# The GRU part of a fused graph network as a node stream and an edge-slot stream, with its residual added on GpSimd

### What is the reference?

```python
h = x @ lin_w.T + lin_b
for i in range(3):
    m = h @ weight[i]
    agg = segment_sum(m[src], dst, num_segments=n)
    h = gru_cell(agg, h)          # r, z: sigmoid of ir + hr, iz + hz; n = tanh(inn + r * hn)
                                  # h = (1 - z) * n + z * h
x = _layernorm(x + h)             # the residual and norm of this part
x = _layernorm(x + gat(x, src, dst))
x = _layernorm(x + edge_conv(x, src, dst, edge_attr_32))
x = _layernorm(x + max_conv_ffn(x, src, dst))
```

### Which lines change?

The seven stages are replaced by five. `prepare_slots` makes lists: for each edge slot its source and destination, whether it continues the run before it (`cont`), and whether it ends its run (`put_t`). `main_chain` runs all three GRU steps for all nodes as if each had no incoming edge, feature-major, in 98 groups of 512 nodes, and stores the states, the normed result and the attention table; in the same stage GpSimd scatters the slot numbers of the last edge of each run into `where` and gathers them back for each edge's source. `compact_gru` runs one step over 50 groups of 512 edge slots: gather the source's state, transpose, a scan that sums each run, gates and update; its slot rows are appended to the node tables, and the third step scatters its rows over those of `main_chain`. The residual of `main_chain` is added on GpSimd. The load of `place_f` moves to the first attention stage. Host-side, `x` is also passed transposed and the edge lists padded.

```diff
+G4 = 4 * P
+GN = NP // G4
+ET = -(-E // (G4 * 10)) * 40
+EP = ET * P
+EG = EP // G4
+EU = 10
+WIDE = 224
+AWAY = 60000
+assert GN % U == 0 and EG % EU == 0 and NP % G4 == 0
...
+def prepare_slots(nc, A, C, where):
+
+
+    with Stage(nc, "slots") as st:
...
+            sp.dma_start(C.cont[:, :], cont_row[0:1, :].partition_broadcast(P)).then_inc(spread, 16)
...
+            dve.tensor_tensor(same[:, :], row[:, :], prv[:, :], ALU.is_equal).then_inc(matched, 1)
+            link = Link(dve, own, 3)
+            link.begin(0)
+            link(dve.tensor_tensor(ends[:, :], dst[:, :], nxt[:, :], ALU.not_equal))
+            link(dve.scalar_tensor_tensor(out=put[:, :], in0=dst[:, :], scalar=-OUTSIDE, in1=ends[:, :], op0=ALU.add, op1=ALU.mult))
+            link(dve.tensor_scalar(C.put_t[:, :], put[:, :], OUTSIDE, None, ALU.add))
...
+def main_chain(nc, C, name, xT_in, h_out, x_out, g_out, where):
...
+            pipeline(sp, GN // U, U, (8, load), (5, store_h(0)), (4, store_h(1)), (1, store_x), (3, store_h(2)), (0, store_g))
...
+                pe.matmul(t1_ps[:, :], C.lin[:, :], xT[j % 7][:, :], start=True, stop=True).then_inc(t1_made, 1)
...
+            def gate(i):
+                def part(k, j):
+                    s = U * k + j
+                    if i == 0:
+                        pe.wait_ge(t1_out, turns1.made("lin", s))
+                    else:
+                        pe.wait_ge(updated[i - 1], s + 1)
+                    h = hT[i][j % 2][:, :]
+                    wait(pe, r_out, gates.free(f"g{i}", s))
+                    pe.matmul(r_ps[:, :], C.whh[:, 0:D], h, start=True, stop=True).then_inc(r_made, 1)
+                    wait(pe, z_out, gates.free(f"g{i}", s))
+                    pe.matmul(z_ps[:, :], C.whh[:, D:2 * D], h, start=True, stop=True).then_inc(z_made, 1)
+                    wait(pe, n_out, cands.free(f"g{i}", s))
+                    pe.matmul(n_ps[cands.bank(f"g{i}", j)][:, :], C.whh[:, 2 * D:3 * D], h, start=True, stop=True).then_inc(n_made, 1)
+                    wait(pe, t0_out, turns0.free(f"h{i}", s))
+                    for a in range(4):
+                        last = pe.transpose(t0_ps[:, a * P:(a + 1) * P], hT[i][j % 2][:, a * P:(a + 1) * P], C.ident[:, :])
+                    last.then_inc(t0_made, 1)
+                return part
+
+            def center(k, j):
+                s = U * k + j
+                pe.wait_ge(joined, s + 1)
+                wait(pe, scaled, s)
+                for a in range(4):
+                    last = pe.matmul(c_ps[:, a * P:(a + 1) * P], hT[3][j % 2][:, a * P:(a + 1) * P], C.center[:, :], start=True, stop=True)
+                last.then_inc(centered, 1)
...
+                for a in range(4):
+                    last = pe.transpose(t1_ps[:, a * P:(a + 1) * P], xn[j % 2][:, a, :], C.ident[:, :])
+                last.then_inc(t1_made, 1)
...
+                    last = pe.matmul((t2_ps, t0_ps)[a // 2][:, (a % 2) * (D + 8):(a % 2 + 1) * (D + 8)],
+                                     x1T[j % 2][:, a * P:(a + 1) * P], C.gat[:, 0, :], start=True, stop=True)
+                last.then_inc(t0_made, 1)
+
+            pipeline(pe, GN // U, U, (6, lin), (5, gate(0)), (4, gate(1)), (3, gate(2)), (2, center), (1, turn), (0, gat))
...
+            def squash(i):
+                def part(k, j):
+                    s, g = U * k + j, f"g{i}"
+                    act.wait_ge(r_made, gates.made(g, s))
+                    wait(act, n_out, cands.free(g, s))
+                    act.activation(r[cands.bank(g, j)][:, :], r_ps[:, :], ACT.Sigmoid, bias=C.col[:, 1:2]).then_inc(r_out, 1)
+                    act.wait_ge(z_made, gates.made(g, s))
+                    wait(act, updated[i], s - 1)
+                    act.activation(z[i][j % 2][:, :], z_ps[:, :], ACT.Sigmoid, bias=C.col[:, 2:3]).then_inc(z_out, 1)
+                    act.wait_ge(t0_made, turns0.made(f"h{i}", s))
+                    wait(act, h_stored[i][j % 2], 16 * (U // 2 * k + j // 2))
+                    act.activation(hn[i][j % 2][:, :, :], t0_ps[:, :].rearrange("p (a d) -> p a d", a=4), ACT.Copy).then_inc(t0_out, 1)
+                    act.wait_ge(n_out, cands.made(g, s))
+                    act.activation(c[i][j % 2][:, :], c[i][j % 2][:, :], ACT.Tanh, bias=C.col[:, 3:4]).then_inc(tanh_out, 1)
+                return part
...
+            pipeline(act, GN // U, U, (6, take), (5, squash(0)), (4, squash(1)), (3, squash(2)), (2, square), (1, copy), (0, put))
...
+                    dve.scalar_tensor_tensor(out=c[i][j % 2][:, :], in0=n_ps[b][:, :], scalar=C.col[:, 4:5], in1=r[b][:, :],
+                                             op0=ALU.add, op1=ALU.mult).then_inc(n_out, 1)
...
+                    link(dve.tensor_tensor(out, h, cc, ALU.subtract))
+                    link(dve.tensor_tensor(out, out, z[i][j % 2][:, :], ALU.mult))
+                    dve.tensor_tensor(out, out, cc, ALU.add).then_inc(updated[i], 1)
...
+            pipeline(dve, GN // U, U, (5, blend(0)), (2, update(2)), (1, scale), (4, blend(1)), (5, update(0)),
+                     (3, blend(2)), (4, update(1)), (2, reduce))
...
+            def root(k, j):
+                s = U * k + j
+                pool.wait_ge(updated[2], s + 1)
+                pool.wait_ge(loaded[j % 7], 16 * (2 * k + j // 7 + 1))
+                pool.sem_inc(issued, 1)
+                pool.tensor_tensor(hT[3][j % 2][:, :], hT[3][j % 2][:, :], xT[j % 7][:, :], ALU.add).then_inc(joined, 1)
+                pool.wait_ge(reduced, s + 1)
+                wait(pool, scaled, s - U + 1)
+                pool.sem_inc(issued, 1)
+                pool.tensor_scalar(rstd[j][:, :], ss[j][:, :], 1.0 / D, EPS, ALU.mult, ALU.add).then_inc(raised, 1)
+                pool.wait_ge(raised, s + 1)
+                pool.tensor_tensor(rstd[j][:, :], rstd[j][:, :], C.minus_half4[:, :], ALU.pow).then_inc(rooted, 1)
+
+            def place(k, j):
+                s = U * k + j
+                wait(pool, put_in[j % 2], 80 * (U // 2 * k + j // 2))
+                pool.tensor_copy(put_id[j % 2][:, :], C.put_t[:, bass.ds(5 * s, 5)])
+                pool.tensor_copy(put_val[j % 2][:, :], C.slot_t[:, bass.ds(5 * s, 5)]).then_inc(listed, 1)
+                pool.wait_ge(listed, s + 1)
+                pool.sem_inc(issued, 1)
+                for i in range(5):
+                    pool.indirect_dma_start(out=where, out_offset=bass.IndirectOffsetOnAxis(ap=put_id[j % 2][:, i:i + 1], axis=0),
+                                            in_=put_val[j % 2][:, i:i + 1], in_offset=None,
+                                            bounds_check=N - 1, oob_is_err=False).then_inc(put_in[j % 2], 16)
+
+            def find(k, j):
+                s = U * (k - 3) + j
+                pool.tensor_copy(src_id[j % 2][:, :], C.src_t[:, bass.ds(4 * s, 4)]).then_inc(listed, 1)
+                pool.wait_ge(listed, 3 * U + s + 1)
+                pool.sem_inc(issued, 1)
+                for i in range(4):
+                    pool.indirect_dma_start(out=src_val[j % 2][:, i:i + 1], out_offset=None, in_=where,
+                                            in_offset=bass.IndirectOffsetOnAxis(ap=src_id[j % 2][:, i:i + 1], axis=0),
+                                            bounds_check=N - 1, oob_is_err=False).then_inc(found, 16)
+                pool.wait_ge(found, 64 * (s + 1))
+                pool.tensor_copy(C.from_t[:, bass.ds(4 * s, 4)], src_val[j % 2][:, :]).then_inc(kept, 1)
...
+def compact_gru(nc, C, name, layer, h_rows, h_in, xc, h_out, rows_out, x=None, x1=None, gtab=None):
...
+            def gather(k, j):
+                s = EU * k + j
+                wait(pool, gathered[j % 5], 64 * uses(k, j, 5))
+                if first:
+                    wait(pool, fetched[j % 5], 64 * uses(k, j, 5))
+                    pool.tensor_copy(xid[j % 5][:, :], C.dst_t[:, bass.ds(4 * s, 4)])
+                pool.tensor_copy(ids[j % 5][:, :], (C.src_t if first else C.from_t)[:, bass.ds(4 * s, 4)]).then_inc(listed, 1)
+                pool.wait_ge(listed, s + 1)
+                wait(pool, turned, s - 4)
+                if first:
+                    wait(pool, x_made, s - 4)
+                pool.sem_inc(issued, 1)
+                for i in range(4):
+                    if first:
+                        pool.indirect_dma_start(out=xg[j % 5][:, i, :], out_offset=None, in_=x,
+                                                in_offset=bass.IndirectOffsetOnAxis(ap=xid[j % 5][:, i:i + 1], axis=0),
+                                                bounds_check=N - 1, oob_is_err=False).then_inc(fetched[j % 5], 16)
+                    pool.indirect_dma_start(out=msg[j % 5][:, i, :], out_offset=None, in_=h_rows,
+                                            in_offset=bass.IndirectOffsetOnAxis(ap=ids[j % 5][:, i:i + 1], axis=0),
+                                            bounds_check=h_rows.shape[0] - 1, oob_is_err=False).then_inc(gathered[j % 5], 16)
...
+            def scatter(k, j):
```

(195 more changed lines are left out.)

386 lines of the change are left out of this document (added).

### What did one profiled run look like?

The page is one execution under the profiler, slowest core; times in us unless marked ns, Lnnn a source line. Parts: engine busy times, 40 slices in busy tenths (PEclk is TensorE's granted clock), DMA queues, the critical chain, the costliest instruction groups (busy, mean ns, idle before and its releaser), DMA issues. The chain is left out here.

```text
span 10751.9 us, 219220 instructions
## 1 busy us (share of the span) xinstructions
PE 7932.7 (74%) x38862; PEld 6084.8 (57%) x39008; DVE 6893.1 (64%) x30907; ACT 4008.4 (37%) x11236; POOL 6982.2 (65%) x7705
## 2 busy tenths in 40 slices
PE   4889998998999866655666640587777765555999
PEld 3766666666666555333454320466666652555898
DVE  3445664665577798768997659643345553566777
ACT  0223432443355433115432117423223332333677
POOL 3356557655777676771476766776578867888454
PEclk5768995997799855568755555579769995777999
DMA  3464443443455422795323876459646663565332
GB/s 101 144 131 113 114 98 102 116 114 92 127 151 153 115 50 57 142 134 150 94 50 85 143 122 204 125 135 132 116 118 159 158 180 98 138 136 130 100 100 92
DMA packets 1525979, 1295.62 MB, mean 121 GB/s; under 512 B 457369, under 2 KB 1448390, under 8 KB 1525197
## 3 DMA queue, kind: packets, MB, share of 16 engines
q1 hardware_dynamic: 1242060, 866.29, 27.2%
q0 software_dynamic: 170752, 318.95, 20.3%
q10 hardware_dynamic: 112896, 107.63, 2.9%
HBM read 811.61 MB, written 482.21 MB: 120 GB/s over the span
## 5 line engine op out<-in xcount | busy, mean ns | idle before, releaser
L925 POOL DMA_INDIRECT G_agg<-table_agg,G_ids x1176 | 1244.3, 1058 | 652.2 <-PE G_t L1136 356.9
L589 PE MATMUL S_acc<-S_msg,S_sel 128*128 128x128 f32 x2000 | 757.0, 481 | 613.5 <-DMA S_msg<-table_ha,S_ids 469.9
L925 POOL DMA_INDIRECT C_agg<-table_agg,C_ids x784 | 915.8, 1168 | 314.6 <-issue 199.7
L925 POOL DMA_INDIRECT M_sm<-table_gsum,M_ids x784 | 857.3, 1094 | 323.2 <-issue 217.4
L589 PEld LDWEIGHTS S_acc<-S_msg,S_sel 128*128 128x128 f32 x2000 | 494.8, 307 | 858.4 <-issue 780.0
L1146 PE MATMUL G_g<-wc,G_hT 128*128 128x384 f32 x2352 | 956.7, 489 | 8.2 <-issue 0.7
L1147 PE MATMUL G_g<-whh,G_hT 128*128 128x384 f32 x2352 | 954.6, 488 | 0.0
L526 POOL DMA_INDIRECT S_msg<-table_ha,S_ids x600 | 600.2, 1000 | 440.4 <-DVE S_ids L510 331.2
L1556 PE MATMUL M_acc<-M_out,ones 128*128 128x256 f32 (+1 forms) x784 | 439.5, 660 | 454.3 <-ACT M_sq L1542 453.7
L717 POOL DMA_INDIRECT A_msg<-table_gtab,A_ids x400 | 404.4, 1011 | 526.0 <-DVE A_idd L746 339.4
L512 DVE TENSOR_SCALAR S_sel<-targets,lists 128x128 f32 (+1 forms) x1000 | 291.7, 292 | 680.9 <-PE S_acc L594 659.3
(11 more groups left out here) (299 smaller groups left out, 25620.9 us busy)
## 6 DMA issues: line engine op xcount, KB each, us to landing
table_agg<-S_out SPq DMA_DIRECT2D x1000, 64.0 KB
M_tb<-table_gtab SPq DMA_DIRECT2D x392, 140.0 KB
G_h<-table_ha SPq DMA_DIRECT2D x392, 128.0 KB
table_gtab<-G_po ACTq DMA_DIRECT2D x196, 140.0 KB
table_gtab<-T_po ACTq DMA_DIRECT2D x196, 140.0 KB
table_gsum<-A_out SPq DMA_DIRECT2D x400, 68.0 KB, 1.6
table_ha<-T_po ACTq DMA_DIRECT2D x196, 128.0 KB
table_hb<-G_out SPq DMA_DIRECT2D x196, 128.0 KB
```

Of the source, the lines that this page charges most:

```text
L589: pe.matmul(acc[j % 4][:, 0:total], sel[j][:, :], msg[j][:, :], start=True, stop=False)
L925: pool.indirect_dma_start(out=self.buf[j][:, i, :], out_offset=None, in_=self.table, in_offset=bass.IndirectOffsetOnAxis(ap=self.ids[j][:, ...
```

### How fast was the old version?

| What | Value |
|---|---|
| median of 3 runs | 10754.19 us (10742.53 to 10755.64) |
| the profiled execution: its own time, its span | 10753.71 us, 10751.9 us |
| PE busy | 7932.7 us (74%) |
| POOL busy | 6982.2 us (65%) |
| DVE busy | 6893.1 us (64%) |
| ACT busy | 4008.4 us (37%) |
| mean granted PE clock, share of 2.4 GHz | 0.753 |
| first load of the GRU part, first gather of the attention stage after it | 416.2 us, 3708.0 us |
| HBM read, written | 811.61 MB, 482.21 MB |

### What was predicted before the run?

GpSimd's in-order transfers were to pace the node stream and the first and third edge-slot stages, TensorE the second. Terms summed to 3,250 us against 3,290, 40 less: 10,710 us, range 10,500 to 10,920.

### Did it help?

Change in run time: +1.8%.

The changed kernel takes 10950.34 us (median of 4 runs, 10943.19 to 10954.83) against 10751.51 us: a ratio of 1.0185, 95% interval 1.0168 to 1.0203. It is about 200 us slower, where 40 us less was predicted. The profiled execution took 10951.35 us.

The account below looks back on a forecast made before the run.

Parts of the forecast that it names:

- an attention stage: First attention stage: the later load of places, moved into it, may cost 10 us.
- The node stream: All nodes, 98 groups of 512: 12.0 us of TensorE work, loop estimated at 13 us a group, 1,310 us with filling.
- GpSimd's in-order loop: Node stream: after the residual, wait for the sum of squares, 0.74 us power, five transfers at 1.3 us; estimated 13 us.
- The third edge-slot stage: Third GRU step on edges, 50 groups: four gathers, eight scatters, power and landing wait, about 18.5 us a group, 950 us.
- a wait for landing rows: Third edge-slot stage: two buffers are reused, so this wait and the power raise 15.7 us to about 18.5 a group.
- The first edge-slot stage: First GRU step on edges, 50 groups: eight gathers a group, 11.0 us, 590 us in all.
- The second: Second edge-slot stage: bound by TensorE, 6.3 us a group, 345 us.
- Lists and stage ends: Slot lists, the broadcast row and stage ends in the replaced stretch: 45 us together, an estimate.
- The last update: Last update stage before the change, read as 900 us; the third edge-slot stage alone was said to be longer.
- The strongest way to the other side: First and third edge-slot stages: TensorE half busy, clock falls, 14.5 and some 21.5 us a group, 11,000 us; no separate chance.
- The sign: Whole kernel: 40 us less than before; chances 0.52 faster, 0.10 the same, 0.38 slower.

### Why was the prediction wrong?

**The main cause.** The change traded stages that TensorE fills for stages that hang on GpSimd's transfers. The new node stream is 1,028 us shorter than the projection and the three updates it replaces, but the three edge-slot stages take 2,020 us where the edge sums took 837. Two of the three, 1,677 us together, are paced by indirect transfers that GpSimd issues one after the other, at 1.28 to 1.30 us; in the third, a round trip through eight of a group's twelve takes as long as GpSimd's whole program for the group. With four of twelve per group left out the third stage fell from 1,047 to 785 us, and with four of eight left out the first fell from 629 to 389 us. Either cut alone put the kernel below the time before.

The count of transfers is not what rose: the GRU part had 1,776 before and has 1,634 now. Before, 1,176 of them fetched sums during the updates, where TensorE was 95 to 98% busy, and the page of before shows GpSimd waiting for it:

```profile
L925 POOL DMA_INDIRECT G_agg<-table_agg,G_ids x1176 | 1244.3, 1058 | 652.2 <-PE G_t L1136 356.9
```

They were hidden. Now 1,000 stand in the first and third edge-slot stages, where TensorE is 69% and 55% busy; the first's 400 gathers and the third's 400 scatters are on the path.

**Where the sum went wrong.** The prediction named the engine that limits each stage, and put the end 240 us too low: 233 of them are 3,250 us for what took 3,475 and an attention stage longer by 8.

- The node stream was put at 13 us a group and 1,310 us; it took 1,427. This is the largest error. The step that failed is the estimate of GpSimd's in-order loop: of 13 us, 0.74 stood for the power and 6.5 for five transfers, which left some 5.8 for the residual and the wait for the sum of squares. The residuals follow each other at 14.05 us on average (first at 112.3, 98th at 1475.0 us). The power over four columns took 1.06 us and not the 0.74 us that the trace of before has for two, and the first transfer after the copy of its list starts 0.88 us after the copy. One turn of the loop, on GpSimd, among the longer of those in which slots are scattered (13.8 us on average):

```profile
403.00 1.29 POOL L2301 TENSOR_TENSOR P_hT<-P_hT,P_xT 128x512 f32<-128x512 f32 x1
408.43 0.19 POOL L2305 TENSOR_SCALAR P_rstd<-P_ss 128x4 f32<-128x4 f32 x1 [4.14 <-DVE P_ss L2285]
408.70 1.05 POOL L2307 TENSOR_TENSOR P_rstd<-P_rstd,minus_half 128x4 f32<-128x4 f32 x1
...
410.92 1.08 POOL L2317 DMA_INDIRECT where<-P_put_val,P_put_id  x1 [0.88 <-POOL P_put_val L2313]
...
417.27 1.30 POOL L2301 TENSOR_TENSOR P_hT<-P_hT,P_xT 128x512 f32<-128x512 f32 x1
```

  The loop is 14.27 us: 5.4 from the residual until the sum of squares is back, 2.5 for the power and the lists, 6.4 for five transfers. The term that was mis-sized is the power with what surrounds it, 2.5 against 0.74 us. In the other 56 groups, where slots are looked up, four transfers are issued, but GpSimd then waits for them to land before it goes on to the next residual. That wait, 103.6 us in all, was put at nothing:

```profile
1004.18 1.00 POOL L2327 DMA_INDIRECT P_src_val<-where,P_src_id  x1 [0.30 <-issue]
1006.84 0.25 POOL L2331 COPY from_t<-P_src_val 128x4 int32 x1 [1.66 <-DMA P_src_val<-where,P_src_id]
1007.08 1.26 POOL L2301 TENSOR_TENSOR P_hT<-P_hT,P_xT 128x512 f32<-128x512 f32 x1
```

  These groups follow each other at 14.2 us on average. GpSimd is busy for 52% of this stage and still sets its period, because a wait for the other engines lies inside its own order. With the lists left out of the loop the stage took 1,264 us and TensorE set a period of 12.5 us, close to the 12.0 us that had been worked out for it.

- The third edge-slot stage was put at 18.5 us a group and 950 us; it took 1,047. The step that failed is the sum of twelve transfers (15.7 us), a power and a wait for landing rows: the wait was added to the four gathers, though they are issued during it, and the way back through the other engines was left out. This shows at the end of the stage, where no gathers are left and GpSimd waits; first GpSimd, then VectorE:

```profile
3386.10 0.43 POOL L2464 TENSOR_SCALAR K_rstd<-K_ss 128x4 f32<-128x4 f32 x1 [5.88 <-DVE K_ss L2689]
3386.61 1.50 POOL L2466 TENSOR_TENSOR K_rstd<-K_rstd,minus_half 128x4 f32<-128x4 f32 x1
...
3390.26 1.09 POOL L2478 DMA_INDIRECT table_x<-K_xn,K_put_id  x1 [1.56 <-ACT K_po L2625]
...
3399.28 0.97 POOL L2478 DMA_INDIRECT table_gtab<-K_po,K_put_id  x1 [0.30 <-issue]
3406.15 0.42 POOL L2464 TENSOR_SCALAR K_rstd<-K_ss 128x4 f32<-128x4 f32 x1 [5.90 <-DVE K_ss L2689]
```

```profile
3401.69 0.69 DVE L2682 TENSOR_TENSOR K_xn<-K_c_ps,K_rstd 128x512 f32<-128x512 f32 x1 [11.21 <-DMA table_gtab<-K_po,K_put_id]
...
3405.24 0.69 DVE L2689 TENSOR_REDUCE K_ss<-K_sq 128x4 f32<-128x512 f32 x1 [1.41 <-ACT K_sq L2609]
```

  The round trip takes 20.05 us without a gather in it: 4.2 from the sum of squares over the power, the list copy and a wait for ScalarE's rows to the first scatter, 10.0 for eight scatters, 1.4 until their rows have landed and VectorE scales the next ones, and 4.5 through the centring and the squares until GpSimd has the next sum. In the groups before, GpSimd fills the last 5.9 us with a list copy and four gathers, 6.15 us (from 2903.39 to 2909.55 us in the trace), so its own program and the round trip are nearly equal, and the period is 19.9 us with the gathers and 19.4 to 20.1 without. What the sum missed is thus 4.5 us of way back, a power of 1.43 us, and about 1 us behind the list copy; in their place it held 5.2 us for the four gathers. It also missed that the filling is not won back: gathers for nine groups are issued before the first scatter, 62 us after the stage begins, and the last groups, which need no gathers, are no shorter for it. Whether more buffers for the landing rows would shorten the stage was not tried; GpSimd's own program, 19.1 us in one group, leaves little to win.

- The first edge-slot stage was put at 590 us and took 629; its period of 11.8 us on average (11.3 to 13.5) against 11.0 is again the two copies and the late first transfer. The second was put at 345 us and took 344, bound by TensorE as said. Lists and stage ends were put at 45 us; the lists took 28, and the stage ends are inside the stages' times. The last update, read from a window of 900 us, took 885 us up to the first gather of the attention stage; the sum does not hang on that.

**The strongest way to the other side** was a clock that falls in the stages where TensorE is half busy, ending at 11,000 us. The clock did fall, to 0.85 and 0.68, and the time ended near there, but not for that reason: the two stages took 11.8 and 19.9 us a group, not the 14.5 and 21.5 of that way, and GpSimd's spacing of transfers did not change when the clock rose to 0.79 with four scatters a group left out.

**The sign** hung on a margin of 40 us between two sums of some 3,250 us, made of one-group estimates multiplied by 98 and 50. An error of 1 us in the node stream's period is 98 us, more than twice that margin.

**The residual on GpSimd** is the smaller part. Moved to VectorE alone it gave back 91 us of the node stream and the kernel still took 1.0102 of the time before.

### What carries over to other kernels?

Cost a stage by the program order of each engine, waits included, and not by its busy time: an engine that is half busy can set the period if one of its waits closes a loop through the others. Here indirect transfers were hidden as long as another engine was full in the same stage; when the work of the full engine is cut, count what GpSimd must issue in the stage that remains. Before a wait is added to a train of transfers, ask which of them are issued during the wait, and follow the round trip until it closes. When two large sums are close, the small terms (a power over twice the columns, the gap after a list copy, the filling of a deep pipeline) decide the sign, and the chances should say so.

### What did the hardware show?

GpSimd's addition of two 128x512 operands takes 1.27 us (median), and VectorE's instructions with two operands in SBUF that run beside it stretch by up to 1.4 us. VectorE in the node stream of the changed kernel, beside the addition that starts at 403.00 us above:

```profile
402.17 0.69 DVE L2269 TENSOR_TENSOR P_hT<-P_hT,P_z 128x512 f32<-128x512 f32 x1
402.90 1.95 DVE L2270 TENSOR_TENSOR P_hT<-P_hT,P_c 128x512 f32<-128x512 f32 x1
404.77 0.74 DVE L2251 SCALAR_TENSOR_TENSOR P_c<-P_n,col,P_r 128x512 f32<-128x512 f32 x1
```

The middle one takes 1.95 instead of 0.69 us. Over the stage VectorE's three update operations are busy for 684.6 us; with the residual on VectorE they take 607.0 and the addition itself 67.9. So GpSimd's addition cost VectorE 77.6 us, more than doing it there. How much depends on what meets: with the lists left out and the addition still on GpSimd, the three take 624.3 us. The instruction that reads one operand from PSUM (line 2251) never took more than 0.752 us, though it ran beside the addition 58 times.

The Trainium skill's page "SBUF — State Buffer", section "Who interferes with whom", states that a VectorE instruction with two SBUF inputs contends with a GpSimd instruction that reads SBUF, and that one with at most one SBUF input, outside the two-port modes, does not. The trace agrees: up to 2.11 us against at most 0.752 us. The Trainium skill's page "GPSIMD Engine Reference", section "8. Key points", says that VectorE is about twice as fast for elementwise work; here it is 0.69 against 1.27 us, 1.8 times.

The power on GpSimd grows with its columns and with what runs beside it: 743 ns for two columns in the last update of the kernel before, 1.06 us for four in the node stream, and 1.43 us on average in the third edge-slot stage:

```profile
L2466 POOL TENSOR_TENSOR K_rstd<-K_rstd,minus_half 128x4 f32<-128x4 f32 x50 | 71.5, 1430 | 4.2
```

In that stage the first two powers and the last, beside which VectorE's update does not run, took 1.05 us; the other 47, all beside it, took 1.37 to 1.51 us. No run was made to part the two.
